# Loading a cross-attention context both as rows and turned, in place of turning two thirds of it on the chip

**Trace summary.** How to read it: one execution, slowest core, us unless ns; L and a number is a source line. 1 busy time by engine, 2 the same in 40 slices (tenths; PEclk the granted TensorE clock), 3 DMA queues, 4 the chain that set the end, 5 groups by cost and what they waited for, 6 DMA issues and landing times. The chain is left out here.

```text
span 495.6 us, 13884 instructions
## 1 busy us (share of the span) xinstructions
PE 428.9 (87%) x5129; PEld 328.8 (66%) x5129; DVE 370.2 (75%) x1681; ACT 211.4 (43%) x401; POOL 130.8 (26%) x176
## 2 busy tenths in 40 slices
PE   8998999989799999999997962687787878696867
PEld 4576777767387687677785921475677676575857
DVE  3897589986555455455465569999999999999571
ACT  1464445566645345345346340424343434424240
POOL 1322122250000000000000015156574838282700
PEclk9997599988999999999999865759696878876686
DMA  9994000021159999999930000000000000000000
GB/s 247 224 197 102 0 0 0 1 86 25 61 128 217 247 208 223 242 208 228 244 86 2 0 2 1 0 3 13 3 11 3 11 0 11 1 3 12 2 13 12
DMA packets 12975, 38.13 MB, mean 77 GB/s; under 512 B 980, under 2 KB 8404, under 8 KB 12660
## 3 DMA queue, kind: packets, MB, share of 16 engines
q1 hardware_dynamic: 12788, 36.98, 31.4%
q10 hardware_dynamic: 144, 0.59, 0.5%
HBM read 36.65 MB, written 0.92 MB: 76 GB/s over the span
## 5 line engine op out<-in xcount | busy, mean ns | idle before, releaser
L1321 PE MATMUL PS<-b_hi,AR 128*128 128x16 f16 x896 | 54.3, 192 | 18.1 <-DVE AR L967 18.1
L1321 PEld LDWEIGHTS PS<-b_hi,AR 128*128 128x128 f16 x896 | 53.5, 107 | 21.2 <-DVE AR L967 21.2
L1322 PE MATMUL PS<-b_lo,AR 128*128 128x16 f16 x896 | 54.2, 192 | 0.0
L1322 PEld LDWEIGHTS PS<-b_lo,AR 128*128 128x128 f16 x896 | 53.6, 106 | 0.0
L358 POOL TENSOR_TENSOR xn<-xn,cexp 128x1280 f16<-128x1280 f16 x14 | 33.5, 2391 | 66.6 <-DVE cand L911 60.8
L1183 PE MATMUL PS<-AR 128*64 128x500 f32 x192 | 43.8, 590 | 2.3 <-ACT AR L526 1.3
L1201 PE MATMUL PS<-AR 125*64 125x128 f32 x768 | 45.6, 275 | 0.0
L806 DVE COPY AR<-PS 125x512 f32<-125x512 f32 x16 | 11.1, 692 | 45.1 <-PE PS L1191 45.1
L1201 PEld LDWEIGHTS PS<-AR 125*64 125x64 f32 x768 | 41.7, 137 | 2.0 <-issue 0.2
L520 ACT ACTIVATE AR<-PS 125x512 f32<-125x512 f32 x32 | 19.1, 597 | 50.8 <-PE PS L1191 50.8
L1291 PE MATMUL PS<-xlT,KB 128*128 (+1 forms) x112 | 30.1, 416 | 11.3 <-ACT AR L612 11.3
(11 more groups left out here) (148 smaller groups left out, 957.3 us busy)
## 6 DMA issues: line engine op xcount, KB each, us to landing
AR<-ctx SPq DMA_DIRECT2D x16, 1344.0 KB
AR<-ctx_t SPq DMA_DIRECT2D x15, 500.0 KB, 9.4
AR<-ctx SPq DMA_DIRECT2D x16, 156.0 KB
KB<-pack_b SPq DMA_DIRECT2D x1, 1280.0 KB, 10.2
XA<-pack_q SPq DMA_DIRECT2D x1, 1024.0 KB, 5.2
out<-res SPq DMA_DIRECT2D x7, 128.0 KB, 1.8
KA<-pack_a ACTq DMA_DIRECT2D x1, 578.0 KB, 4.8
XA<-x SPq DMA_DIRECT2D x2, 224.0 KB
```

The lines of the kernel that those rows point to most:

```text
L1321: mm(o, pick_u[:, n, :], b_hi[:, :, n], start=True, stop=False)
L1322: last = mm(o, pick_u[:, n, :], b_lo[:, :, n], start=False, stop=True)
```

**Starting point.**

| | before |
|---|---|
| time, median of 3 | 488.4 us |
| time of the profiled execution (its span) | 495.6 us |
| TensorE matmuls, busy | 428.9 us (87%) |
| VectorE, busy | 370.2 us (75%) |
| ScalarE, busy | 211.4 us (43%) |
| DMA, all bytes | 38.13 MB, mean 77 GB/s |
| granted TensorE clock, 150 to 186 us | 1.00 |

**Reference program.**

```python
def reference(x, ctx_1024, ...):                     # x (32, 56, 128), ctx_1024 (32, 1500, 128)
    x = x + self_attention(layernorm(x))             # 16 heads of 8, rotary, w_proj, b_proj
    x = x + _L0_xattn_ref(layernorm(x), ctx_1024, ctx_1024, wq, wk, wv, w_proj, b_proj)
    x = x + _L0_ffn_ref(x, ...)                      # batch norm, product keys, top 8, gelu
    return x

def _L0_xattn_ref(xq, xk, xv, wq, wk, wv, w_proj, b_proj):
    q = jnp.einsum('bnc,cd->bnd', xq, wq)
    k = jnp.einsum('bmc,cd->bmd', xk, wk)
    v = jnp.einsum('bmc,cd->bmd', xv, wv)
    attn = jnp.einsum('bnd,bmd->bnm', q, k) * SCALE
    attn = jax.nn.softmax(attn, axis=-1)
    x = jnp.einsum('bnm,bmd->bnd', attn, v)
    x = jnp.einsum('bnd,dc->bnc', x, w_proj) + b_proj
    return x
```

**Patch.** The context arrives in two arrays. `ctx` is laid out per pair as 128 partitions, of which 125 hold data and 3 hold zeros, with both batch entries of a partition in one contiguous row of 12,288 bytes; one load brings a pair. `ctx_t` holds the whole turned context of a pair, 128 rows of 12,000 bytes; one load brings a pair, into one of three buffers. Two of these are loaded at the start of the kernel, one of them into the tiles `xlT` and `x2T`, which are used later; the third lies where the self-attention has its tiles. All context transposes on TensorE are gone, with their PSUM copies, and so is the GpSimd copy of the queries. The projected output has a PSUM bank of its own, the step on TensorE is written out and not looped, ScalarE copies two of the three groups of turned probabilities where it copied the first and the last, and VectorE takes the maximum earlier in its step. The core of the diff:

```diff
--- before.py
+++ after.py
@@ -35,9 +35,8 @@
...
         xn_ = sb("xn", [128, PAIRS, C])
         x2 = sb("x2", [128, PAIRS, C])
-        x2T = sb("x2T", [128, TOK])
-        xlT = sb("xlT", [128, TOK])
+        XT = sb("XT", [128, 2 * TOK])
+        xlT = XT[:, 0:TOK]
+        x2T = XT[:, TOK:2 * TOK]
...
-        ring = [take(CTXF).rearrange("p (b t c) -> p b t c", b=2, t=NT) for _ in range(RING)]
-        after_ring = used[0]
-        ctxT = [take(2 * CTX).rearrange("p (b g m) -> p b g m", b=2, g=NG) for _ in range(2)]
+        ring_rows = [take(CTXF) for _ in range(RING)]
+        ring = [r.rearrange("p (b t c) -> p b t c", b=2, t=NT) for r in ring_rows]
+        turned_rows = [XT[:, 0:2 * CTX], take(2 * CTX)]
+        shared = used[0]
+        turned_rows.append(take(2 * CTX))
+        ctxT = [r.rearrange("p (b g m) -> p b g m", b=2, g=NG) for r in turned_rows]
         prob2 = [take(CTX) for _ in range(2)]
         prob2T = take(NT * 128).rearrange("p (t n) -> p t n", t=NT)
-        q2 = [take(128) for _ in range(2)]
         o2 = take(128)
         oT = take(128)
-        used[0] = after_ring
+        used[0] = shared
         xc = [take(C) for _ in range(2)]
         xcT = [take(128) for _ in range(2)]
         rope = take(4 * 128)
...
-        Q_BANKS = (0, 0, 0, 7)
-        T_BANKS = ((3, 4), (5, 6), (3, 4))
-        T_BANKS_0 = ((1, 2),) * 3
+        Q_BANKS = (0, 4, 3, 4)
         P_BANKS = (5, 6, 3)
+        O_BANK = 7
+
+        def y_bank(p):
+            return O_BANK if isinstance(p, int) and p == PAIRS - 1 else 4
 
...
@@ -255,31 +255,29 @@
             load_rows(1)
             load_rows(2)
             sp.dma_start(KA[:, first_a:na], pack_a[:, first_a:na]).then_inc(s["ka2_in"], 16)
+
+            def load(p):
+                sp.dma_start(ring_rows[p % RING], ctx[p]).then_inc(s[f"ctx{p % RING}"], 16)
+
+            def load_turned(p):
+                n = p % TURNS_AHEAD
+                sp.dma_start(turned_rows[n], ctx_t[p]).then_inc(s[f"cT_in{n}"], 16)
+
+            for p in range(RING):
+                load(p)
+                if p < TURNS_AHEAD - 1:
+                    load_turned(p)
             sp.dma_start(KB[:, :], pack_b).then_inc(s["kb_in"], 16)
-
-            def load(p, slot):
-                src = ctx[bass.ds(2 * p, 2), :, :].rearrange("b (p t) c -> p b t c", t=NT)
-                for a, z in ((0, SPREAD), (SPREAD, ROWS)):
-                    sp.dma_start(ring[slot][a:z], src[a:z]).then_inc(s[f"ctx{slot}"], 16)
-
-            for p in range(RING):
-                load(p, p)
             sp.wait_ge(s["bias_added"], PAIRS)
             sp.dma_start(fwq, pack_q).then_inc(s["kb_in"], 16)
-
-            def load_turned(p, par):
-                sp.dma_start(ctxT[par][:, :, NG - 1, :], ctx_t[bass.ds(p, 1), :, :].rearrange("o c (b m) -> c (o b) m", b=2)).then_inc(s[f"cT_in{par}"], 16)
             sp.wait_ge(s["x1_done"], PAIRS)
-            load_turned(1, 1)
-            with sp.Fori(0, PAIRS // RING - 1) as i:
-                for j in range(RING):
-                    sp.wait_ge(s["s2_psum"], i * RING + (j + 1))
-                    load_turned(i * RING + (j + 2), j % 2)
-                    sp.wait_ge(s["o2_psum"], i * RING + (j + 1))
-                    load((i + 1) * RING + j, j)
-            for p in range(PAIRS - RING + 2, PAIRS):
-                sp.wait_ge(s["s2_psum"], p - 1)
-                load_turned(p, p % 2)
+            load_turned(TURNS_AHEAD - 1)
+            for p in range(TURNS_AHEAD, PAIRS):
+                sp.wait_ge(s["s2_psum"], p - TURNS_AHEAD + 1)
+                load_turned(p)
+                if p >= RING:
+                    sp.wait_ge(s["o2_psum"], p - RING + 1)
+                    load(p)
...
-            pool.wait_ge(s["q2_copied"], 1)
-            for p in range(2):
-                nc.gpsimd.tensor_copy(q2[p], q2T[:, p * 128:(p + 1) * 128]).then_inc(s["q2_ready"], 1)
-            pool.wait_ge(s["q2_copied"], 4)
-            with pool.Fori(0, PAIRS // 2 - 1) as i:
-                for j in range(2):
-                    pool.wait_ge(s["s2_psum"], 2 * i + (j + 1))
-                    pool.sem_inc(s["apart_pool"], 1)
-                    nc.gpsimd.tensor_copy(q2[j], q2T[:, bass.ds((2 * i + 2 + j) * 128, 128)]).then_inc(s["q2_ready"], 1)
-
...
-            def ctx_copies(p, par, groups=range(TURNED), banks=T_BANKS):
-                for g in groups:
-                    act.wait_ge(s["cT_psum1"], turned(p, g))
-                    nc.scalar.activation(ctxT[par][:, 1, g, :], bank(banks[g][1], 0, TG * ROWS), ACT.Copy).then_inc(s["cT_a"], 1)
-
...
-            maximum(0)
-            ctx_copies(1, 1)
+            maximum(1)
             prob_copy(0, 0)
-            maximum(1)
 
             def step(p, par):
                 normalise(p - 1, 1 - par)
-                ctx_copies(p + 1, 1 - par)
+                maximum(p + 1)
                 residual(p - 1, 1 - par)
                 prob_copy(p, par)
-                maximum(p + 1)
...
-            def ctx_transposes(p, slot, groups=range(TURNED), banks=T_BANKS):
-                for g in groups:
-                    for b in range(2):
-                        if banks is T_BANKS_0:
-                            if g:
-                                pe.wait_ge(s["cT_d" if b == 0 else "cT_a"], g)
-                        for k in range(TG):
-                            last = nc.tensor.transpose(bank(banks[g][b], k * ROWS, (k + 1) * ROWS), ring[slot][0:ROWS, b, g * TG + k, :],
-                                                       ident[0:ROWS, 0:ROWS])
-                        last.then_inc(s[f"cT_psum{b}"], 1)
...
@@ -1171,84 +1118,79 @@
                     queries(0)
             self_attention(pe, step)
 
-            def scores(p, par, use=0):
-                pe.wait_ge(s["q2_ready"], p + 1)
-                for g in range(NG):
-                    if g < TURNED or at(p, 0):
-                        pe.wait_ge(s["cT_d"], turned(p, g))
-                        pe.wait_ge(s["cT_a"], turned(p, g))
+            def scores(p, groups):
+                n = p % TURNS_AHEAD
+                if groups[0] == 0:
+                    pe.wait_ge(s["q2_copied"], p // 4 + 1)
+                    pe.wait_ge(s[f"cT_in{n}"], 16 * (p // TURNS_AHEAD + 1))
+                    if p:
+                        pe.wait_ge(s["p2_ready"], p)
                     else:
-                        pe.wait_ge(s[f"cT_in{par}"], 16 * use)
+                        pe.wait_ge(s["s1_read"], PAIRS)
+                for g in groups:
                     for b in range(2):
-                        last = mm(PS[b * TP:(b + 1) * TP, g, 0:TG * ROWS], q2[par][:, b * TP:(b + 1) * TP], ctxT[par][:, b, g, :], **one)
-                last.then_inc(s["s2_psum"], 1)
-
-            def products(p, par, slot):
+                        last = mm(PS[b * TP:(b + 1) * TP, g, 0:TG * ROWS], q2T[:, p * 128 + b * TP:p * 128 + (b + 1) * TP], ctxT[n][:, b, g, :], **one)
+                if groups[-1] == NG - 1:
+                    last.then_inc(s["s2_psum"], 1)
+
+            def prob_turns(p):
                 pe.wait_ge(s["p2_ready"], p + 1)
                 for g in range(NG):
                     for k in range(TG):
                         t = g * TG + k
                         last = nc.tensor.transpose(bank(P_BANKS[g], k * 128, k * 128 + 128)[0:ROWS, :],
-                                                   prob2[par][:, t * ROWS:(t + 1) * ROWS], ident)
+                                                   prob2[p % 2][:, t * ROWS:(t + 1) * ROWS], ident)
                     last.then_inc(s["p2T_psum"], 1)
+
+            def sums(p):
+                slot = p % RING
+                pe.wait_ge(s[f"ctx{slot}"], 16 * (p // RING + 1))
                 for g in range(NG):
-                    if g == 1:
+                    if g < 2:
+                        pe.wait_ge(s["p2T_a"], 2 * p + (g + 1))
+                    else:
                         pe.wait_ge(s["p2T_d"], p + 1)
-                    else:
-                        pe.wait_ge(s["p2T_a"], 2 * p + (1 if g == 0 else 2))
                     for t in range(g * TG, (g + 1) * TG):
                         for b in range(2):
-                            last = mm(bank(7, 0, 128)[b * TP:(b + 1) * TP, :], prob2T[0:ROWS, t, b * TP:(b + 1) * TP],
+                            last = mm(bank(O_BANK, 0, 128)[b * TP:(b + 1) * TP, :], prob2T[0:ROWS, t, b * TP:(b + 1) * TP],
                                       ring[slot][0:ROWS, b, t, :], start=t == 0, stop=t == NT - 1)
                 last.then_inc(s["o2_psum"], 1)
 
             def turn(p):
 
                 pe.wait_ge(s["o2_ready"], p + 1)
-                nc.tensor.transpose(bank(7, 128, 256), o2, ident).then_inc(s["o2T_psum"], 1)
+                if p:
+                    pe.wait_ge(s["x2_done"], p + 1)
+                nc.tensor.transpose(bank(y_bank(p), 128, 256), o2, ident).then_inc(s["o2T_psum"], 1)
 
             def project(p):
```

(126 more changed lines are left out.)

**Outcome.** Run time went down by 5.0%.

The kernel takes 464.2 us after the change (median of 4, 463.9 to 464.6) against 488.9 us before (median of 4; the 488.4 above is that of the first 3): 24.7 us less, a ratio of 0.950 (95% interval 0.946 to 0.955).

A forecast was written before the change was run, and what follows sets the result against it. The prediction took TensorE and DMA to be at their limit together. TensorE alone would save 15 x 2.1 + 4 = 36 us; with imperfect interlocking 32 counted, so 488.4 - 32 = 456 us, range 448 to 474.

The forecast's parts named there:

- interlock with DMA: In the cross-attention, TensorE and DMA interlock imperfectly, so 32 us were counted as saved where TensorE alone would save 36.
- the rest of the kernel: Outside the cross-attention stage: the prediction's sum counted no gain or loss there.
- the cut into 112 and 13 partitions: Context row loads: the split, not the engines' limit, causes their 202 GB/s; a 128-row load ran at 395 GB/s.
- The other side that the prediction named: Cross-attention: sustained traffic, not the split, sets the rate; at 224 GB/s, 516 us; chance of slower by over 0.5%: 0.09.
- The term of TensorE's step: Cross-attention: each step loses two transpose batches of 1.07 and 1.02 us, counted as 15 x 2.1 us saved.
- The start of the stage: Start of the cross-attention: the first pair's transposes and copies go, an estimated 4 us saved.

**Why the prediction was right.**

The prediction was 456 us with a range of 448 to 474; 464.2 lies inside, and the mechanism is the one it named. The gain forecast was 32 us (36 on TensorE, less 4 for an interlock with DMA) and the one measured 24.7. Three terms of the sum were mis-sized, and a fourth, the rest of the kernel, was put at nothing. The interlock that did not come made up for 4 us of what the others lacked, and that part is luck.

**The main cause.** The change takes sixteen context transposes per pair off TensorE, which was busy without a gap in this stage, before and after. The step fell from 9.14 to 7.43 us. With the transposes put back on TensorE, and nothing else, the changed kernel took 492.2 us for 464.2: all of the gain goes with them.

**What made it possible.** In place of the transposes 1.1 MB more per pair comes by DMA, and before the change DMA was already busy 0.97 of the time. The prediction read this share against the rate: 224 GB/s, while a load over 128 partitions ran at 395 GB/s in the same trace, and took the cut into 112 and 13 partitions for the cause. It was: with the cut alone put back the changed kernel moved 248 and then 220 GB/s and took 524.7 us, slower than before the change; with the rows in pieces of 6,144 bytes as before it stayed at 464.3. The other side that the prediction named, 516 us at 224 GB/s, is about what the change would have been without the padding. The Trainium skill bears on this: the page "DMA: Bandwidth & Descriptors", section "The descriptor swizzle", says that in a transfer to 128 partitions each DMA engine writes one port of its own. The page lists the engines for 128 partitions only; that 112, seven to an engine, would lose this matching is an inference. Its section "Why a DMA increments its semaphore by 16 and not by 1" says that a load is spread over the largest number of engines up to 16 that divides the slowest dimension of both its sides, here the partitions, which makes 13 engines for 13 partitions. The runs agree that 128 partitions in one load are fast (405 to 427 GB/s) and 112 plus 13 slow; no run here shows which of the two loads of a cut pair, or which port, costs the time, and that mechanism stays argued.

**The term of TensorE's step: 2.1 us forecast, 1.71 measured.** The prediction added the durations of the two groups of transposes, 1.07 and 1.02 us. Matmuls overlap, and a group's duration holds a tail that the next one hides: from start to start the groups took 0.91 us (177.14 to 178.05) and 0.85 us (178.16 to 179.01), 1.76 together. The small transpose of the output, which stood between them for 0.11 us, now takes 0.26, and other seams moved by as little. Thirteen regular steps so gave 13 x 1.71 = 22.2 us where 27.3 were forecast. The two last steps gave more than the 4.2 forecast, 2.9 and 3.6 us, where the kernel before had idle gaps, and the term as a whole came to 28.7 us for 31.5.

**The start of the stage: 4 us less forecast, 1 us more measured.** The first pair's transposes left the start as forecast, but what remains there waits for VectorE and ScalarE. In the changed kernel TensorE stood idle for 1.76 and 1.96 us, its clock was at half from 122.8 to 129.6 us, and the scores of the second pair took 4.88 us in place of 2.74. Three matmuls put into the gaps kept the clock at full and brought the time to 461.2 us. The prediction had looked at TensorE's work and not at its idle gaps, which work taken away leaves longer: in the kernel before, with padded loads, the longest gaps at this place are 0.88 and 1.32 us and the clock is full (1.00 from 118 to 138 us).

**The interlock with DMA.** The prediction took 4 us off for it. There is none: with half the bytes of 12 row loads left out the step stayed at 7.43 us and the time at 464.0. DMA is busy 1.00 of the time at 420 GB/s and still holds nothing up.

**The account.** It compares the profile of the kernel before with padded loads (489.6 us, as fast as before) and the one after, and starts from the load of pack_q, which both issue at the end of the self-attention.

| stretch | padded before, us | after, us | difference |
|---|---|---|---|
| start of the span to the load of pack_q | 94.73 | 95.81 | +1.1 |
| to the first sums | 34.75 | 35.78 | +1.0 |
| to the sums of the fifteenth pair (14 steps) | 129.09 | 103.98 | -25.1 |
| to the sums of the last pair | 8.48 | 4.90 | -3.6 |
| to the end of the span | 220.35 | 222.33 | +2.0 |
| span | 487.4 | 462.8 | -24.6 |

The first row is scatter: with the same work up to there the five other variants of the changed kernel issue this load at 94.7 to 95.6 us. In the fourth row the padded kernel waited 1.06 us for the residual on VectorE, and the twelve transposes behind that gap took 2.92 us for 1.58; the new order at the end of the stage has neither. The last row but one is no scatter: from the last sums to the end of the span the two profiles with the old order take 220.2 and 220.4 us, and the six with the new one 222.0 to 223.4. What costs these 2 us stays open.

**What to carry to other kernels.**

A DMA share near 1 does not say that the engines are at their limit: set it beside the GB/s, and compare these with the fastest load of the same trace. Where a load is cut into pieces of fewer partitions, pad it to 128 and load it whole; alone this may gain nothing, but it gives room to trade work of the engine that bounds the stage for traffic. Price a group that is taken out from start to start, not by its duration, and look at what idle gaps it leaves to the clock.

**What the runs showed of the hardware.**

- The same bytes at the same step (about 221 GB/s) kept the DMA engines busy 0.97 of the time with loads cut at 112 partitions, and 0.60 with loads of 128. The load with three partitions of zeros was the cheaper one; 125 partitions in a single load were not run.
- The slow loads also slow the fast ones beside them: with the cut put back, the turned loads of 128 partitions stood between the row loads, and the whole moved at 220 GB/s from 210 to 246 us. Row loads at 202 GB/s and turned ones at 424, one after the other, would make an estimated 274.
- A DMA share of 1.00 at 421 GB/s and one of 0.89 at 316 GB/s went with the same step: the share was no measure of the bytes asked for.
- Idle gaps of 1.8 and 2.0 us on TensorE at the seam of two stages went with a clock at half for 6.8 us; with three matmuls in them the clock stayed at full, and the kernel was 3.0 us faster.
